# x rows in a ring, scaled into PSUM, first neighbour gathered plainly, list sums beside the adjacency stream

### What is the reference?

```python
# x: 2048 x 512, adj: 2048 x 2048 of 0 and 1 with a full diagonal, about 3 ones a row; rel_pair_index: 10000 x 2
q = (x[sub] @ Wq.T + bq).reshape(-1, 8, 64)          # sub, obj = rel_pair_index[:, 0], [:, 1]
k = (x[obj] @ Wk.T + bk).reshape(-1, 8, 64)
att = (q * k).sum(-1) / 8
scores = 0, att at [sub, obj], -inf where adj is 0, 1e-7 on the diagonal
x = layernorm(x + softmax(scores).sum(heads) / 8 @ x)
A = (adj + adj.T) * 0.5 + I
dinv = A.sum(1) ** -0.5
x = layernorm(x + adj @ (dinv[:, None] * A * dinv[None, :]) @ x)
```

### Which lines change?

The x rows no longer go to v but to a ring xr of six tiles. ScalarE writes their scaled part into PSUM banks 2 and 3, and the product of the further neighbours adds to it there; two products in prime_sums write both banks once beforehand. The first neighbour is gathered into v without adding, and only the second adds. The rows of v are cleared first, and own_t lives in the upper half of v until its sums are taken. All lists go through lbuf; the sums of six of them stand among the searches of the adjacency blocks, the last two among the matches. The list weights and row scales are computed before the edges. The roll and the diagonal are one tensor (facts), the pairs come as one prepared tensor, and both are the first loads of the SyncE queue. The neighbour lists of the further neighbours come in three batches instead of two, the ring gbuf has seven tiles instead of six, the second gather follows the first by two tiles instead of three, and the weights Wq and Wk are loaded when the last search is over, the rest of x behind them.

```diff
-        own_t = sb("own_t", [P, OT, N], F32)
+        NX = 6
+        xr = sb("xr", [P, NX, D], F32)
...
+        roll_t, diag_t = facts_t[:, NT:NT + 1], facts_t[:, 0:NT]
+        own_t = v32[:, NT // 2:NT, :].rearrange("p t d -> p (t d)").rearrange("p (b n) -> p b n", b=OT)
+        lists = {S0: lbuf[:, 0, :], S0 + 1: lbuf[:, 1, :], S1: lbuf[:, 0, :], S1 + 1: lbuf[:, 1, :],
                  RS: lbuf[:, 0, :], RS + 1: lbuf[:, 1, :]}
...
-        BATCHES = ((0, 8), (8, 16))
+        BATCHES = ((0, 2), (2, 9), (9, 16))
...
-        LIST_ORDER = (S0, S0 + 1, S1, S1 + 1, 0, 1, RS, RS + 1)
+        LIST_ORDER = (0, 1, S0, S0 + 1, S1, S1 + 1, RS, RS + 1)
+        SUM_AT = {4: 0, 5: 1, 7: S0, 8: S0 + 1, 11: S1, 12: S1 + 1}
...
             def load_x(c):
-                sp.dma_start(v32[:, 2 * c:2 * c + 2, :], x_tiles[:, 2 * c:2 * c + 2, :]).then_inc(x_in[c], 16)
-
+                if 2 * c >= NX:
+                    sp.wait_ge(scaled, 2 * c + 2 - NX)
+                at = 2 * c % NX
+                sp.dma_start(xr[:, at:at + 2, :], x_tiles[:, 2 * c:2 * c + 2, :]).then_inc(x_in[c], 16)
+
+            sp.dma_start(facts_t[:], facts).then_inc(facts_in, 16)
+            sp.dma_start(pair_i[0:64], pairs_2.rearrange("q (n c) -> q n c", c=2)).then_inc(pairs_in, 16)
             for J in range(NT):
                 load_tile(J)
-            for c in range(4):
+                if J == 3:
+                    for b in range(OT):
+                        sp.dma_start(own_t[:, b, :], adj2[blk(b), 1, :]).then_inc(l_in[b], 16)
+            for c in range(NX // 2):
                 load_x(c)
-            for b in range(OT):
-                sp.dma_start(own_t[:, b, :], adj2[blk(b), 1, :]).then_inc(l_in[b], 16)
-            for c in range(4, NT // 2):
-                load_x(c)
-            sp.wait_ge(summed, LIST_ORDER.index(S1 + 1) + 1)
+            sp.wait_ge(cast, NT)
+            sp.wait_ge(found, NT)
             for n, w in enumerate((wq_t, wk_t)):
                 sp.dma_start(wt[:, n], w.rearrange("(c p) e -> p c e", p=P)).then_inc(w_in, 16)
             for n, b in enumerate((bq, bk)):
                 sp.dma_start(bias[:, n, :], b.rearrange("(a d) -> a d", a=1).broadcast_to((P, D))).then_inc(b_in, 16)
+            for c in range(NX // 2, NT // 2):
+                load_x(c)
             sp.wait_ge(bad_set, 1)
             bad = sp.value_load(n_bad[0:1, 0:1])
...
                 if k < S1:
-                    pool.wait_ge(cleared, 3 + b)
-                elif k < RS:
-                    pool.wait_ge(cast, NT)
-                    pool.wait_ge(found, NT)
+                    pool.wait_ge(cleared, 2 + b)
                 else:
-                    pool.wait_ge(summed, LIST_ORDER.index(S0 + b) + 1)
+                    pool.wait_ge(summed, LIST_ORDER.index(k - OT) + 1)
                 pool.indirect_dma_start(lists[k], None, adj_both,
                                         bass.IndirectOffsetOnAxis(ap=u32(idx), axis=0),
                                         bounds_check=N - 1, oob_is_err=False).then_inc(l_in[k if k < RS else k - S1], 16)
...
-            def add_slot(t, s, done):
+            def add_first(t):
+                if t == NT // 2:
+                    pool.wait_ge(cleared, 6)
+                pool.wait_ge(found, t + 1)
                 pool.indirect_dma_start(v32[:, t, :], None, x_pad,
-                                        bass.IndirectOffsetOnAxis(ap=u32(nbr_u[:, t, s:s + 1]), axis=0),
-                                        bounds_check=N - 1, oob_is_err=False, compute_op=ALU.add).then_inc(done[t % 4], 16)
-
-            def add_first(t):
-                pool.wait_ge(scaled, t + 1)
-                pool.wait_ge(found, t + 1)
-                add_slot(t, 0, g0_in)
+                                        bass.IndirectOffsetOnAxis(ap=u32(nbr_u[:, t, 0:1]), axis=0),
+                                        bounds_check=N - 1, oob_is_err=False).then_inc(g0_in[t % 4], 16)
 
             def add_second(t):
                 pool.wait_ge(g0_in[t % 4], 16 * (t // 4 + 1))
                 if t >= 4:
                     pool.wait_ge(g1_in[t % 4], 16 * (t // 4))
-                add_slot(t, 1, g1_in)
+                pool.indirect_dma_start(v32[:, t, :], None, x_pad,
+                                        bass.IndirectOffsetOnAxis(ap=u32(nbr_u[:, t, 1:2]), axis=0),
+                                        bounds_check=N - 1, oob_is_err=False, compute_op=ALU.add).then_inc(g1_in[t % 4], 16)
...
-            pool.wait_ge(cast, NT // 2)
             gather_list(S0)
             gather_list(S0 + 1)
+            for h in range(2):
+                pool.memset(v32[:, 4 * h:4 * h + 4, :], 0.0).then_inc(cleared, 1)
+            pool.wait_ge(summed, OT)
+            pool.memset(v32[:, NT // 2:NT, :], 0.0).then_inc(cleared, 1)
             gather_list(S1)
             gather_list(S1 + 1)
-            pool.wait_ge(cleared, 2)
-            for t in range(6):
-                gather_x(t)
             gather_list(RS)
             gather_list(RS + 1)
-            gather_x(6)
+            pool.wait_ge(cleared, 5)
+            for t in range(9):
+                gather_x(t)
...
             pool.wait_ge(pid_set, 1)
             pool.indirect_dma_start(e_pair[:], None, pairs,
                                     bass.IndirectOffsetOnAxis(ap=u32(e_pid[:, 0:1]), axis=0)).then_inc(pair_in, 16)
-            gather_x(7)
+            gather_x(9)
+            gather_x(10)
             pool.wait_ge(idx_set, 1)
-            pool.wait_ge(summed, LIST_ORDER.index(S1 + 1) + 1)
             for n, dst in enumerate((xi, xj)):
                 pool.indirect_dma_start(dst, None, x_pad,
                                         bass.IndirectOffsetOnAxis(ap=u32(e_idx[:, n:n + 1]), axis=0),
                                         ).then_inc(x_edges_in, 16)
-            gather_x(8)
-            gather_x(9)
+            gather_x(11)
+            gather_x(12)
             pool.wait_ge(nbr_set, 1)
             for s in range(2):
                 pool.indirect_dma_start(ge[:, s, :], None, x_pad,
                                         bass.IndirectOffsetOnAxis(ap=u32(e_nbr[:, s:s + 1]), axis=0),
                                         ).then_inc(ge_in, 16)
-            for t in range(10, NT + ADD_GAP):
+            for t in range(13, NT + ADD_GAP):
                 gather_x(t)
...
+            def prime_sums():
+                for b in (2, 3):
+                    last = pe.matmul(bank[:, b, :], ident16[:], own8[:, 0, 0:D], start=True, stop=True)
+                last.then_inc(primed, 1)
+
             def row_sums(t):
                 pe.wait_ge(rest_in[t % NG], 16 * (t // NG + 1))
                 pe.wait_ge(spread_set, t + 1)
-                if t == 0:
-                    pe.wait_ge(rest_idx, NB_)
-                if t >= 2:
-                    pe.wait_ge(v_set, t - 1)
-                pe.matmul(bank[:, 2 + t % 2, :], spread[:, t % 4, :], gbuf[:, t % NG, :], start=True, stop=True).then_inc(s_mm, 1)
+                pe.wait_ge(scaled, t + 1)
+                pe.matmul(bank[:, 2 + t % 2, :], spread[:, t % 4, :], gbuf[:, t % NG, :], start=False, stop=True,
+                          skip_group_check=True).then_inc(s_mm, 1)
...
+                if q == 10:
+                    pe.wait_ge(rest_idx, NB_)
+                    prime_sums()
...
             def scale_x(t):
                 if t % 2 == 0:
                     act.wait_ge(x_in[t // 2], 16)
+                if t == 0:
+                    act.wait_ge(primed, 1)
+                if t >= 2:
+                    act.wait_ge(v_set, t - 1)
                 act.wait_ge(coef_set, batch_of[t] + 1)
-                act.activation(v32[:, t, :], v32[:, t, :], ACT.Copy, scale=row(RATIO)[:, t:t + 1]).then_inc(scaled, 1)
-
-            act.wait_ge(cleared, 1)
-            for part in (0, 32):
-                act.dma_start(pair_i[part:part + QP], pairs.rearrange("(q n) c -> q n c", q=QP)).then_inc(pairs_in, 16)
-            act.dma_start(roll_t[:], roll).then_inc(roll_in, 16)
-            act.dma_start(diag_t[:], diag).then_inc(diag_in, 16)
+                act.activation(bank[:, 2 + t % 2, :], xr[:, t % NX, :], ACT.Copy, scale=row(RATIO)[:, t:t + 1]).then_inc(scaled, 1)
+
             for J in range(NT):
...
-            for t in range(NT):
-                scale_x(t)
             act.wait_ge(deg_set, 1)
             act.sqrt(row(ROOT), deg[:]).then_inc(deg_root, 1)
-            act.wait_ge(e_deg, 1)
-            act.sqrt(ec(E_ROOT), ec(E_DEG)).then_inc(e_root, 1)
-            act.wait_ge(xt_tr, 1)
-            for n in range(2):
-                act.copy(xT[:, n, :, :].rearrange("p c e -> p (c e)"), bank[:, 4 + n, :]).then_inc(xt_out, 1)
-            for n in range(4):
-                diag_mats(n)
             act.wait_ge(list_deg, 1)
             act.sqrt(l_root[:], l_deg[:]).then_inc(list_root, 1)
             list_mats()
+            for t in range(2):
+                scale_x(t)
```

(156 more changed lines are left out.)

3 lines of the change are left out of this document (removed).

### Where does the old version spend its time?

How to read it: one execution, slowest core, us unless ns; L and a number is a source line. 1 busy time by engine, 2 the same in 40 slices (tenths; PEclk the granted TensorE clock), 3 DMA queues, 4 the chain that set the end, 5 groups by cost and what they waited for, 6 DMA issues and landing times.

```text
span 264.0 us, 2925 instructions; the slowest of 8 cores (256.5 to 264.0 us)
## 1 busy us (share of the span) xinstructions
PE 141.3 (54%) x990; PEld 82.8 (31%) x990; DVE 159.3 (60%) x416; ACT 106.2 (40%) x170; POOL 100.2 (38%) x74
## 2 busy tenths in 40 slices
PE   0000123343354097835000469859896999999930
PEld 0000101122232033203000267337665875444400
DVE  4079675964455767999300896797656793275060
ACT  1419987766668940400000000855435522042110
POOL 5970000300000182288883188888888300000000
PEclk9999999999999999965555555999998899999995
DMA  8854999999999999363577089987674400000002
GB/s 221 259 181 130 278 300 294 314 293 315 336 321 349 318 342 255 64 98 50 109 216 149 19 191 314 203 117 115 103 117 85 73 24 0 0 2 0 5 1 86
DMA packets 13874, 43.89 MB, mean 166 GB/s; under 512 B 3673, under 2 KB 3673, under 8 KB 11069
## 3 DMA queue, kind: packets, MB, share of 16 engines
q1 hardware_dynamic: 6400, 26.22, 32.1%
q0 software_dynamic: 7104, 17.24, 30.0%
q10 hardware_dynamic: 348, 0.17, 0.3%
HBM read 52.07 MB, written 0.52 MB: 199 GB/s over the span
## 4 chain that ended last, share of the span: by engine, by line
PE 28%; DMA 26%; ACT 13%; DVE 11%; issue 9%; POOL 5%; SPq 4%; ACTq 0%; POOLq 0%; DVEq 0%
DMA v<-in_x 12%; PE bank L606 10%; DMA stage<-in_adj 6%; ACT a L808 5%; DMA roll_t<-in_roll 5%; PE bank L590 4%; DMA e_pair<-in_pairs,e_pid 4%; PE bank L573 4%; POOL v L450 3%; PE bank L613 3%; PE bank L705 3%; SPq L372 2%; ACT own L830 2%; DVE nbr_u L1022 2%; SPq L379 1%
## 5 line engine op out<-in xcount | busy, mean ns | idle before, releaser
L450 POOL DMA_INDIRECT v<-in_x,nbr_u x32 | 53.8, 1680 | 17.9 <-DMA v<-in_x,nbr_u 9.5
L1022 DVE FIND_INDEX8 nbr_u<-eights,stage 128x8 uint32<-128x2056 f32 x16 | 36.7, 2294 | 0.0
L531 PE MATMUL bank<-ones_h,a 128*128 128x1 f16 x224 | 8.2, 166 | 45.2 <-ACT a L808 45.2
L606 PE MATMUL bank<-v,w_all 128*128 128x512 f32 x64 | 28.6, 592 | 0.0
L808 ACT ACTIVATE a<-stage 128x2048 fp8e4<-128x2048 f32 x14 | 26.8, 1911 | 2.1 <-DMA stage<-in_adj 2.1
L531 PEld LDWEIGHTS bank<-ones_h,a 128*128 128x128 fp8e4 x224 | 7.1, 105 | 50.2 <-ACT a L808 50.1
L573 PE MATMUL bank<-gbuf,spread 128*128 128x512 f32 x32 | 20.7, 734 | 2.6 <-DVE v L1122 2.0
L469 POOL DMA_INDIRECT gbuf<-in_x,rest_i x16 | 17.9, 1116 | 7.9 <-PE bank L573 4.4
L903 ACT ACTIVATE e_sm<-e_sm 128x1 f32<-128x1 f32 x1 | 0.2, 203 | 49.5 <-DVE e_sm L1252 49.5
L590 PE MATMUL bank<-r_list,s_list 128*128 128x128 f16 x256 | 19.8, 228 | 0.0
L1021 DVE TENSOR_TENSOR stage<-stage,off_diag 128x128 f32<-128x128 f32 x16 | 4.6, 289 | 23.5 <-ACT a L808 23.5
(11 more groups left out here) (305 smaller groups left out, 308.7 us busy)
## 6 DMA issues: line engine op xcount, KB each, us to landing
stage<-in_adj SPq DMA_DIRECT2D x16, 1024.0 KB, 9.4
v<-in_x SPq DMA_DIRECT2D x8, 512.0 KB, 13.2
own_t<-in_adj SPq DMA_DIRECT2D x2, 1024.0 KB, 16.6
stage<-in_wq_t SPq DMA_DIRECT2D x1, 1024.0 KB
stage<-in_wk_t SPq DMA_DIRECT2D x1, 1024.0 KB
v<-in_x,nbr_u POOLq DMA_INDIRECT x32
out_dram<-x_own SPq DMA_DIRECT2D x2, 256.0 KB, 2.9
gbuf<-in_x,rest_i POOLq DMA_INDIRECT x16
```

What stands on the lines that cost most here:

```text
L450: pool.indirect_dma_start(v32[:, t, :], None, x_pad, bass.IndirectOffsetOnAxis(ap=u32(nbr_u[:, t, s:s + 1]), axis=0), bounds_check=N - 1, ...
L531: last = pe.matmul(bank[:, 4, j:j + 1], tile[:, blk(j)], ones_h[:, 0:1], start=(J == 0 and j == 0), stop=(J == NT - 1), skip_group_check=True)
L606: last = pe.matmul(bank[:, b, :], w_all[:, t, blk(b)], v32[:, t, :], start=(t == 0), stop=(t == NT - 1))
L1022: dve.max_index(nbr_u[:, J, :], eights[:, 0, :], stage[:, J % NS, :]).then_inc(found, 1)
```

### How fast was the old version?

| | |
|---|---|
| time, median of 3 (lowest to highest) | 269.14 us (264.09 to 274.76) |
| the profiled execution: time, span of the slowest core | 265.82 us, 264.0 us |
| spans of the 8 cores | 256.5 to 264.0 us |
| busy: PE, DVE, ACT, POOL | 54%, 60%, 40%, 38% of the span |
| moved by DMA | 43.89 MB, 17.24 MB of it by the gathers |
| chain that ended last, by engine | PE 28%, DMA 26%, ACT 13%, DVE 11% |

### Did it help?

New time over old: 1.123, so slower.

The changed kernel takes 296.2 us (median of 4 runs, 295.13 to 298.64) against 266.6 us of the kernel before beside it: 1.123 times the time, 95% interval 1.111 to 1.136. It is 30 us slower, where 17 us less were forecast. Beside the later runs the kernel before took 264.0 and 263.9 us.

What follows compares the result with a forecast made beforehand. Bounds: adjacency stream up to 88 us, then small DVE steps, TensorE over the last 30 us, with a waiting hole between. Sum: 265.8 - 16 - 4.6 - 6.8 + 7 + 4 = 249.4 us; predicted 249, range 237 to 262.

Steps and rivals of the forecast that it cites:

- The hole between e_pid and the use of e_pair: On DVE, 23.5 us from e_pid (122.27) to its first use (145.75); about 7.5 kept, so 16 us less.
- Work ahead of e_pid: Before e_pid and live_ids: two list sums less (4.6 us), list weights, scales and add_rows(0) 7 more, adjacency stream 4 more.
- The stream's term: Adjacency stream: own_t and two more lists, 6.3 MB or 19 us, about 15 given back, so 4 us more.
- The term for the sums: On DVE, two of eight list sums of 2.28 us stood ahead of e_pid and leave: 4.6 us less.
- The first loads give back part of the stream: Filling the first 20 us (0.75 busy) and the 12.1 us roll_t wait gives back about 15 of 19 us.
- Three list sums less behind edge_neighbours: On DVE, three list sums of 2.28 us between edge_neighbours and the list weights leave: 6.8 us less.
- The tail keeps its length: Last 30 us, bound by a never idle TensorE: length unchanged, no term in the sum.
- The x ring as a serial loop: ACT, TensorE and DVE tied into one loop, over 6 us a row pair, holding own_y back; ends at about 272 us.

### Why was the prediction wrong?

The main cause of the slowdown is the order in which the queues of DVE, ACT and TensorE take their work, and not the work. Little work was added: DVE is busy 166.5 us after and 159.3 before, ACT 105.4 and 106.2. (TensorE's 155.4 and 141.3 us are told of below.) But the change made each tile of x rows a chain over three engines (ACT scales into PSUM, TensorE adds the further neighbours, DVE adds and frees the bank), put the DVE end of it two tiles ahead of the edge steps, and put the ACT end behind the saving of own weights. DVE then waited 68.0 us for row sums, against 11.3. The edge scores show how that holds up other work: they began 4.7 us after their projection was there (182.6 to 187.3 us, slowest core), since they stood behind a row add that began only at 185.7 us. Each engine has its own stream of instructions, and the streams meet only at semaphores, as the Trainium skill says in Trainium Architecture — The Big Picture, section Inside one NeuronCore. The trace agrees: that row add stood for 22.7 us until TensorE's row sum released it.

The number that shows the cause: with the adds put back behind the edge steps, the projection back ahead of the own weights and the scalings (and one Exp with them) moved ahead of the savings on ACT, all else as changed, the kernel took 261.4 us instead of 296.2.

Part of the loss is TensorE's speed. It had two products more (992 instructions against 990) and was busy 14 us longer on the slowest core, since products of the same shapes took longer (those of the matches 24.9 against 21.3 us, the projection of the edges 10.1 against 7.1); with the three orders mended it was busy 144.2 us. The score product is an example:

```profile
192.37 3.53 PE L696 MATMUL bank<-stage,ones 128*128 128x512 f32 x4 [6.67 <-DVE stage L1301]
```

TensorE had stood 6.67 us for DVE, the granted clock was 0.57 from 192.3 to 196 us, and the product took 3.53 us. Before, without such a wait and at a granted clock of 1.00, it took 1.88 us. How much of the 30 us this makes was not separated.

Point by point:

- **The hole between e_pid and the use of e_pair shrinks by 16 us.** Right in kind and nearly in size: on the median core from 23.5 to 5.5 us, 18 us. The gathers of the first neighbour no longer wait for scaled x, and the long list gathers are done earlier; which of the two did how much was not tried.
- **Work ahead of e_pid: two sums less, 7 us and 4 us more, so e_pid about 6 us later.** It came 11.0 us later. The stream's term was right in size (the last search 3.4 us later, 4 forecast). The term for the sums was miscounted: two list sums left this stretch, but two others of 2.27 us each came in among the matches of the pairs, so that nothing was saved. TensorE also stopped at the two products that write the PSUM banks beforehand, until the last neighbour list was on DVE (it stood 7.0 us on the slowest core, of which 2.0 us came back to DVE as a wait); with these products left out, together with the scaled part, e_pid came about 2 us sooner.
- **The first loads give back part of the stream.** They came sooner (the pairs in 4.5 us instead of 12.1 for the roll). But on the slowest core DVE ran through four blocks and then stood 10.7 us at 28 to 39 us, waiting for the next block's cast, with DMA at 340 GB/s and own_t and two lists in that traffic. The stretch as a whole came out as forecast; what the early start alone gave was not separated.
- **Three list sums less behind edge_neighbours, 6.8 us less.** This gave almost nothing, since that work had run beside the projection of the edges on TensorE. In the kernel before, on the slowest core:

```profile
166.85 7.13 PE L633 MATMUL bank<-stage 128*128 128x512 f32 x16 [1.16 <-ACT stage L906]
...
176.02 0.13 DVE L976 RECIPROCAL e_sm<-e_sm 128x1 f32<-128x1 f32 x1
```

The projection ended at 173.98 us and DVE began the scores at 176.02 us, so at most 2 us could be had. In the changed kernel the stretch from the payload product to the end of the projection even grew from 20.9 to 29.0 us, because own_weights(0) and (1), ready early thanks to those sums, had been placed ahead of the projection; with the projection first again and the adds back it took 21.2 us. Without the scaled part in PSUM and with the adds back, putting the projection first was worth 2 to 4 us (265.7 to 263.9, ratios 1.010 to 0.994).
- **"The tail keeps its length".** From the product of w_all with row_hot to the first output add 38.9 us became 43.0. On the median core it took 43.0 us in every run with the scaled part in PSUM, also with the three orders mended, and 38.9 us in every run without it. So the scaled part in PSUM costs 4 us here that the orders don't give back.
- **The x ring as a serial loop, 272 us, named as the strongest way to lose.** This is the step that failed: the new order of the queues had no term in the sum, the loop was put at nothing there, and the chance of being slower at 0.06. The measured loss was five times the 6 us of that 272. The mechanism was the right one to fear, but it was given to the ring itself. Through the same two banks tiles can go at one every 5 us or so; what made it one every 9 us was ACT's order, where scale_x stood behind the savings, and what held up the edge steps was where add_rows stood in DVE's queue. Both could be read in the diff before any run: add_rows(4) had moved ahead of edge_scores, while its row sum stood on TensorE behind the projection and own_weights(2), and scale_x(8) stood behind norm_out(0).

**Why no single undo showed it.** The waits in one queue hide those in the next. Putting only the orders of the adds and the projection back gained 11 us, taking only the scaled part out of PSUM (DVE adds it instead) 10 us, both together 32 us (263.9).

**Where the expected gain went.** With the orders mended the changed kernel ties the kernel before, 0.994 (0.988 to 0.9999). On its median core the first output add comes 7.7 us sooner (240.4 against 248.1), but the slowest core sets the time, and the spans spread wider: 244.1 to 259.4 us in an execution of 261.27 us, 254.3 to 261.1 us in one of 262.87 us of the kernel before. Why the slow cores keep less of the gain was not tried and stays open.

### What carries over to other kernels?

When work is handed round several engines, write the queues side by side and for each instruction that waits ask what stands behind it and doesn't need it. An instruction that frees others (a scaling, a step of the long chain) belongs ahead of one that waits for a slow producer. A gain found on one wait of the chain holds only if nothing in the new order waits in its place, so price the order as a term of its own; and when undoing one part gains less than expected, undo two together before calling either innocent. And work taken off an engine shortens a stretch only by as much as that engine was the last to arrive at its end.

### What did the runs show of the hardware that was not expected?

A plain indirect gather of 128 rows of x keeps POOL busy 1.00 us, the same gather with an add 1.68 us on the mean and 1.57 in the median (the page after, each 16 times; busy us, mean ns, idle before):

```profile
L468 POOL DMA_INDIRECT v<-in_x,nbr_u x16 | 26.9, 1680 | 17.1 <-DMA v<-in_x,nbr_u 13.1
...
L460 POOL DMA_INDIRECT v<-in_x,nbr_u x16 | 16.0, 999 | 4.3 <-issue 4.0
```

The row of the adding gather also shows a wait of 13.1 us: the first plain gather, issued right behind two list gathers of 2 MB each, landed that late.

The granted clock of the record doesn't always show TensorE's speed. In the kernel before, on its slowest core, the products of the matches (500 columns each) started every 0.42 us up to 107 us, which is 1.2 GHz, and every 0.21 us behind that, which is 2.4 GHz:

```profile
106.73 0.63 PE L599 MATMUL bank<-key_r,key_l 65*128 65x500 f16 x1
107.15 0.55 PE L600 MATMUL bank<-sgn,l 128*128 128x500 fp8e4 x1
...
107.97 0.37 PE L599 MATMUL bank<-key_r,key_l 65*128 65x500 f16 x1
108.18 0.37 PE L600 MATMUL bank<-sgn,l 128*128 128x500 fp8e4 x1
...
90.00:115.00 25.00, 16.75 (x92) 6.56 (x92) 20.41 (x77) 9.22 (x14) 12.33 (x9) 0.99 0.77 216
```

The last row is the window from 90 to 115 us, and its granted clock is 0.99. On the slowest core of the changed kernel the products kept to 0.42 us up to 126 us, at a recorded 1.00; on four of its eight cores some went at 0.21 us.
